# Attention's first norm and weight splits moved into the convolution's last steps, and finer waits on a stack's own rows

**Profiler page.** How to read it: one execution, slowest core, us unless ns; L and a number is a source line. 1 busy time by engine, 2 the same in 40 slices (tenths; PEclk the granted TensorE clock), 3 DMA queues, 4 the chain that set the end, 5 groups by cost and what they waited for, 6 DMA issues and landing times. The chain is left out here.

```text
span 2762.3 us, 82690 instructions
## 1 busy us (share of the span) xinstructions
PE 2532.5 (92%) x35488; PEld 1318.1 (48%) x35488; DVE 1855.5 (67%) x2359; ACT 1544.9 (56%) x2626; POOL 1486.1 (54%) x1137
## 2 busy tenths in 40 slices
PE   4899567999999999999999999988499999999999
PEld 3565234554554555555545555544144444444444
DVE  5887258888898898898888888885333333333332
ACT  2434035767676676676676677776344444444443
POOL 3555155778878887887788777777210101111010
PEclk9789788999999999999999999999799999999999
DMA  3121232113113113112131121110301101010100
GB/s 140 57 95 65 105 87 73 36 39 108 39 33 105 43 33 101 33 50 85 33 107 36 39 81 48 33 48 2 114 24 36 34 23 46 23 46 23 36 32 23
DMA packets 67534, 152.95 MB, mean 55 GB/s; under 512 B 13313, under 2 KB 17342, under 8 KB 67198
## 3 DMA queue, kind: packets, MB, share of 16 engines
q1 hardware_dynamic: 67198, 148.05, 16.8%
HBM read 59.17 MB, written 37.75 MB: 35 GB/s over the span
## 5 line engine op out<-in xcount | busy, mean ns | idle before, releaser
L1386 POOL TENSOR_TENSOR b_pair<-b_ex 128x512 f32<-128x512 f32 x768 | 981.4, 1303 | 311.7 <-ACT b_ex L1258 310.8
L1258 ACT ACTIVATE b_ex<-b_st 128x512 f32<-128x512 f32 x1536 | 870.1, 598 | 383.2 <-PE b_st L919 345.2
L1093 DVE TENSOR_REDUCE b_mxp<-b_mx 128x4 f32<-128x2048 f32 x384 | 877.0, 2284 | 134.8 <-PE b_mx L935 132.0
L919 PE MATMUL b_st<-b_qst,b_kst 97*32 97x256 f16 (+2 forms) x10944 | 558.7, 277 | 24.1 <-DMA b_qst<-b_shift 9.0
L1642 DVE TENSOR_TENSOR c_gs<-c_g,c_gs 128x512 f16<-128x512 f32 x192 | 133.8, 697 | 481.7 <-ACT c_gs L1715 481.7
L1563 PE MATMUL c_hid<-c_z,c_wi 128*128 128x512 f16 x1728 | 406.6, 381 | 11.3 <-DVE c_z L1635 11.3
L919 PEld LDWEIGHTS b_st<-b_qst,b_kst 97*32 97x32 f16 (+2 forms) x10944 | 247.2, 95 | 332.8 <-ACT b_ex L1258 178.2
L952 PE MATMUL b_pv<-b_ex,b_v 128*32 128x256 f32 x6144 | 403.4, 382 | 1.6 <-ACT b_pvs L1266 1.2
L1578 PE MATMUL c_acc<-c_gs,c_wo 128*128 128x512 f16 x1728 | 404.0, 379 | 0.0
L1711 ACT ACTIVATE c_g<-c_hid,c_bias 128x512 f32<-128x512 f32 x192 | 131.4, 685 | 363.5 <-PE c_hid L1563 363.3
L1563 PEld LDWEIGHTS c_hid<-c_z,c_wi 128*128 128x128 f16 x1728 | 169.6, 98 | 228.5 <-issue 20.7
(11 more groups left out here) (169 smaller groups left out, 2795.8 us busy)
## 6 DMA issues: line engine op xcount, KB each, us to landing
a_x<-in_x SPq DMA_DIRECT2D x8, 1536.0 KB, 9.2
after_conv<-a_x SPq DMA_DIRECT2D x24, 512.0 KB, 2.6
b_xl<-after_conv SPq DMA_DIRECT2D x8, 1536.0 KB, 9.9
b_qst<-b_staged0q SPq DMA_DIRECT2D x192, 64.0 KB, 2.4
b_kst<-b_staged0k SPq DMA_DIRECT2D x192, 64.0 KB, 2.0
b_v<-b_vstaged SPq DMA_DIRECT2D x24, 512.0 KB, 3.5
b_xr<-after_conv SPq DMA_DIRECT2D x8, 1536.0 KB, 7.7
after_attention<-b_xr SPq DMA_DIRECT2D x8, 1536.0 KB, 5.9
```

The source lines that it names most:

```text
L919: last = nc.tensor.matmul(st[n % NST][c:c + tile, j * QUERIES:(j + 1) * QUERIES], kst[g][0:depth, s, kt * P + c:kt * P + c + tile], qst[g] ...
L1093: nc.vector.reduce_max(mxp[x % 2][:, w // 2, :, w % 2], mx[:, :, :], AX_X).then_inc(mx_taken, 1)
L1258: nc.scalar.activation(ex[u % 2][e][s][:, :], st[n % NST][:, :], ACT.Exp, scale=SCALE).then_inc(exp_ready, 1)
L1386: nc.gpsimd.tensor_tensor(pair[u % 2][s][:, :], ex[u % 2][0][s][:, :], ex[u % 2][1][s][:, :], ALU.add).then_inc(pair_ready, 1)
```

**Starting point.**

- median of 3 runs: 2761.72 us (2760.1 to 2765.17)
- the profiled execution's own time; its span: 2764.13 us; 2762.3 us
- mean granted clock of TensorE: 0.964 of full speed
- busy: PE, VectorE, ScalarE, GpSimd: 92%, 67%, 56%, 54% of the span
- exponentials (L1258), 1536 of 128 x 512: 870.1 us busy, 598 ns each

**Computes.**

```python
x = x + conv(group_norm(x))      # 1x1 over [channels, 28 local correlations] -> 384 channels
t = to_tokens(x)                 # [8, 1024, 384]
t = t + attention(layer_norm(t)) # 12 heads of 32: softmax(q k^T / sqrt(32)) v, then Wo and bo
t = t + ffn(layer_norm(t))       # 384 -> 1536, exact gelu, -> 384
```

**Patch.** Buffers, semaphores and constants that convolution and attention both use go into one object, `Shared`, which outlives the convolution. The convolution's steps load image 0 of its own output and attention's weights (SyncE, step 5) and image 1 (step 6), split the weights (steps 6 and 7), and normalise and split image 0 (steps 6 to 8), in buffers that the convolution no longer needs. In step 7 the selection of the last image stands ahead of the convolve of image 6. In every step the sums of squares are folded by halves, and the residuals of the correlations stand ahead of the next features on VectorE. Attention's prologue begins with the projections. The count of stacking DMAs of a group is kept by three semaphores (own rows, other rows, v) in place of one: a wave waits for own rows, the scores for the others, the values for v. In the prologue own rows are issued ahead of the others, the waves stand beside projections 6 to 13 in place of 10 to 17, and group 2 is stacked during the first units.

```diff
 
+class Shared:
+
+
...
+        self.first_x = N.sb("first_x", [P, KC, NPIX])
+        self.next_x = N.sb("next_x", [P, KC, NPIX])
+        self.z = N.sb("z", [P, KC, NPIX])
+        self.sums = N.sb("sums", [P, NPIX])
+        self.turned = N.sb("turned", [P, NPIX])
...
+    def halves_of_z(self):
+
+        flat = self.z[:, :, :].rearrange("p k n -> p (k n)").bitcast(F16)
+        return [flat[:, s * KC * NPIX:(s + 1) * KC * NPIX].rearrange("p (k n) -> p k n", k=KC)
+                for s in range(2)]
...
+        stage_w = S.weights[:, KC * NPIX:KC * (NPIX + C)]
+        stage_c = S.weights[0:NC + 1, KC * (NPIX + C):KC * (NPIX + C) + C]
-        x = [N.sb(f"x{p}", [P, KC, NPIX]) for p in range(NX)]
+        first, then = n_images % NX, (n_images + 1) % NX
+        x = [{first: S.first_x, then: S.next_x}.get(p) or N.sb(f"x{p}", [P, KC, NPIX]) for p in range(NX)]
+        f = [S.weights[:, 0:KC * NPIX].rearrange("p (k n) -> p k n", k=KC), N.sb("f1", [P, KC, NPIX])]
+        sq = S.z
+        sqs = S.sums
...
-                if real(s) and real(s + 3):
-                    if s + 3 >= NX:
-                        sp.wait_ge(stored[(s + 3) % NX], dmas(s + 3 - NX, KC))
-                    load(s + 3)
                 if real(s - 1):
...
+                if real(s) and real(s + 3):
+                    if s + 3 >= NX:
+                        sp.wait_ge(stored[(s + 3) % NX], dmas(s + 3 - NX, KC))
+                    load(s + 3)
+                if s + 3 == n_images:
+                    sp.wait_ge(stored[first], dmas(n_images - NX, KC))
+                    sp.wait_ge(stored[0], dmas(0, KC))
+                    sp.dma_start(S.first_x[:, :, :], image_tile(out, 0)).then_inc(S.first_loaded, 16)
+                    for n, w in enumerate((w_q, w_k, w_v, w_o)):
+                        sp.dma_start(S.attention_stage(n).rearrange("p (k n) -> p k n", k=KC),
+                                     w.rearrange("(k p) n -> p k n", p=P)).then_inc(S.w_loaded[n], 16)
+                    sp.dma_start(S.bo[:, :], b_o).then_inc(S.b_loaded, 16)
+                if s + 2 == n_images:
+                    sp.wait_ge(stored[then], dmas(n_images + 1 - NX, KC))
+                    sp.wait_ge(stored[1], dmas(1, KC))
+                    sp.dma_start(S.next_x[:, :, :], image_tile(out, 1)).then_inc(S.x_loaded, 16)
...
             def squared_norms(i):
-                pe.wait_ge(folded, 2 * i + 2)
                 wait(pe, norm_ready, 2 * i)
                 for h in range(HALVES):
+                    pe.wait_ge(folded, 4 * i + 2 * h + 2)
                     nc.tensor.matmul(stat[:, half(h)], ones[:, :], sqs[:, half(h)],
                                      start=True, stop=True).then_inc(ssq_ready, 1)
+
+            def mean(h):
+                pe.wait_ge(S.mean_set, 1)
+                pe.wait_ge(norm_ready, 2 * n_images)
+                pe.wait_ge(S.x_folded, 2 * h + 2)
+                nc.tensor.matmul(stat[:, half(h)], S.mean_w[:, :], sqs[:, half(h)], start=True, stop=True
+                                 ).then_inc(S.mean_ready, 1)
+
+            def var(h):
+                pe.wait_ge(S.centred, KC * (h + 1))
+                pe.wait_ge(S.sq_folded, 2 * h + 2)
+                nc.tensor.matmul(stat[:, half(h)], S.mean_w[:, :], sqs[:, half(h)], start=True, stop=True
+                                 ).then_inc(S.var_ready, 1)
...
+                    if i == n_images - 2 and n in (3, 5):
+                        var(n // 2 - 1)
...
+                if s == n_images - 1:
+                    for h in range(HALVES):
+                        mean(h)
+                    select(s)
...
-                if real(s):
-                    wait(pe, chi_ready, CHIGH * s)
-                    wait(pe, clo_ready, CHUNKS * s)
+                if real(s) and s < n_images - 1:
                     select(s)
...
+            def weight_low(n):
+                dve.wait_ge(S.w_high, n + 1)
+                h, l = (t[:, :, :].rearrange("p k n -> p (k n)") for t in ws[n])
+                nc.vector.scalar_tensor_tensor(l, S.attention_stage(n), WSCALE, h, ALU.mult, ALU.subtract
+                                               ).then_inc(S.w_low, 1)
+
+            def centre(h):
+                dve.wait_ge(S.mean_ready, h + 1)
+                for k in range(KC):
+                    nc.vector.tensor_tensor(S.first_x[:, k, half(h)], S.first_x[:, k, half(h)],
+                                            stat[:, half(h)], ALU.subtract).then_inc(S.centred, 1)
+
+            def turn_var(h):
+                dve.wait_ge(S.var_ready, h + 1)
...
+            def beside_last(s, n):
+
+                if s == n_images - 1 and n == 3:
+                    turn_var(0)
+                if s == n_images - 1 and n == 5:
+                    turn_inverse(0)
+                    normalise(0)
+                    turn_var(1)
+                if s == n_images and n == 0:
+                    z_low(0)
+                if s == n_images and n == 1:
+                    turn_inverse(1)
+                    normalise(1)
+                if s == n_images and n == 2:
+                    z_low(1)
...
             def step(s, p):
                 if real(s):
                     wait(dve, corr_ready, s)
                     keep_shifts(s, 0)
+                if s == n_images - 1:
+                    weight_low(2)
+                    weight_low(3)
...
+                if s == n_images - 1:
+                    for h in range(HALVES):
+                        centre(h)
+                    correlation_low(s, p)
                 for n in range(EV):
                     if real(s - 1):
                         evict(s - 1, n)
+                    beside_last(s, n)
                     if real(s + 1) and n < KC:
                         unit_features(s + 1, 1 - p, n)
...
+                if s == n_images - 2:
+                    weight_low(0)
+                    weight_low(1)
+                if real(s) and s < n_images - 1:
+                    correlation_low(s, p)
                 if real(s + 2):
                     features(s + 2, p)
-                if real(s):
-                    correlation_low(s, p)
...
+            def square(h):
+                act.wait_ge(fn_ready, KC * n_images)
+                for k in range(KC):
+                    act.wait_ge(S.centred, KC * h + k + 1)
+                    wait(act, S.sq_folded, 2 * h + max(k - 1, 0))
+                    into = sqs[:, half(h)] if k == 0 else square_scratch
+                    nc.scalar.activation(into, S.first_x[:, k, half(h)], ACT.Square).then_inc(S.squared, 1)
...
+                if s == n_images - 2:
+                    act.wait_ge(flo_ready, KC * (n_images - 1))
+                    act.wait_ge(set_up, SETUP)
+                    for n in range(4):
+                        act.wait_ge(S.w_loaded[n], 16)
+                        nc.scalar.activation(ws[n][0][:, :, :].rearrange("p k n -> p (k n)"),
+                                             S.attention_stage(n), ACT.Copy, scale=WSCALE
+                                             ).then_inc(S.w_high, 1)
+                if s == n_images - 1:
+                    square(0)
                 if real(s):
...
+                if s == n_images - 1:
+                    square(1)
+                    z_high(0)
+                    z_high(1)
...
+                if s == n_images - 2:
+                    for h in range(HALVES):
+                        fold_x(h)
+                if s == n_images - 1:
+                    for h in range(HALVES):
+                        fold_square(h)
+                    for h in range(HALVES):
+                        invert(h)
...
+                    for h in range(HALVES):
+                        pool.wait_ge(squared, KC * (s + 2) + 2)
+                        nc.gpsimd.tensor_tensor(sqs[:, half(h)], sq[:, 0, half(h)], sq[:, 1, half(h)], ALU.add
+                                                ).then_inc(folded, 1)
+                        pool.wait_ge(folded, 4 * (s + 2) + 2 * h + 1)
+                        pool.wait_ge(squared, KC * (s + 3))
+                        nc.gpsimd.tensor_tensor(sqs[:, half(h)], sqs[:, half(h)], sq[:, 2, half(h)], ALU.add
+                                                ).then_inc(folded, 1)
...
+            def own(g, part, h):
+                rows = slice(h * HEAD, (h + 1) * HEAD)
+                sp.dma_start((qst, kst)[part][g][rows, h, :], staged[g % 2][part][0][rows, :]
+                             ).then_inc(own_stacked[g], 16)
+
+            def others(g, part, h):
+                low, high = [r for r in range(4) if r != h and r != (0 if h == HG - 1 else HG - 1)]
+                for r, s in ((low, 1 - part), (high, part)):
+                    sp.dma_start((qst, kst)[part][g][r * HEAD:(r + 1) * HEAD, h, :],
+                                 staged[g % 2][part][s][h * HEAD:(h + 1) * HEAD, :]
+                                 ).then_inc(others_stacked[g], 16)
+
```

(232 more changed lines are left out.)

136 lines of the change are left out of this document (43 added, 93 removed).

**After the run.** The kernel now needs 1.4% less time.

The changed kernel took 2724.11 us (median of four runs, 2719.81 to 2727.45) against 2762.34 us for the kernel before beside it: 38.2 us less, a ratio of 0.9857 with a 95% interval of 0.9844 to 0.9869. The profiled execution took 2723.35 us, its span 2721.6 us.

The account below looks back on a forecast made before the run. The prediction took the chain from the convolution's last output to the first attention scores as what counts. Minus 35, plus 1 and minus 10 us made minus 44 us: 2718 us, range 2706 to 2733.

Parts of the forecast that it names:

- The step that the first projection follows the convolution's end at once: Convolution's last eviction to first projection: the 39.8 us between them shrink to some 5 us, minus 35 us.
- The step that the convolution itself loses 1 us: Convolution: variance products and moved pieces between convolve steps cost plus 1 us, at most plus 7; last shifts start no earlier.
- The step that 18 projections and the stacks take 51 us instead of 61.8: First projection to first scores: SyncE's stack issues, 0.7 us each, set the pace; 51 us instead of 61.8, minus 10 us.
- The feared slowing of the exponentials in the shared buffers: Attention's exponentials, 870.1 us in all: if 6% slower at shared addresses, plus 52 us, about 2770 us; chance of slower 0.02.
- The convolution's term: Convolution up to its last eviction: added work between convolve steps costs plus 1 us, at most plus 7.
- the projections' term: Stretch from first projection to first scores, 18 projections with stacking: 51 us instead of 61.8, minus 10 us.

**Why the prediction was right, and where its terms were off.**

The time was forecast at 2718 us, 44 us less than before; it came out at 2724.11 us, 38.2 us less. The main cause of the measured outcome: attention's norm of image 0, the loads and the weight splits no longer stand between the convolution's last eviction and the first projection. That stretch fell from 39.1 to 3.7 us, and with the convolution's part of the change alone, the prologue's old order kept, the kernel took 2727.86 us, 36.2 us less than the kernel before.

- The step that the first projection follows the convolution's end at once, minus 35 us, was right: minus 35.4. The moved work found room in stretches where its engines had stood idle: from 260 to 320 us VectorE is busy for 37.0 of 60 us, where it was for 22.5. The largest idle stretch, PE's wait for the last image's shifted rows, is still there, 10.7 us long.
- The step that the convolution itself loses 1 us was wrong in sign: it ended 2.8 us sooner. The forecast said that selecting the last image earlier could not start its shifts sooner, since SyncE first has to issue the stores of the image before. It overlooked that the shifts had gone at 303.8 although the last eviction of those stores began at 299.2; in between they waited for the selected rows. With the selection ahead they follow the stores at 301.1. With the selection put behind the convolve again, the shifts went at 303.5 and the last eviction came at 329.0 instead of 326.1 us. That is where it was before (328.9), so the moved work and the residuals moved ahead of the features, which the forecast counted as nothing, together cost the convolution nothing in that execution.
- The step that 18 projections and the stacks take 51 us instead of 61.8, minus 10 us (10.8 by its own two figures), was the one that failed: they took 60.5, and 61.7 before. The forecast summed SyncE's issues, 0.7 us each, and placed the landing of the values of group 1 about 50 us after the first projection; they landed after 59.4. It left out a wait inside that list: ahead of the shift rows SyncE waits for the memsets of all constant rows, and the change had moved the last group's memsets behind the power of image 1's norm on GpSimd. SyncE issued nothing for 10.4 us, and sixteen stacking DMAs and the values, which needed no memset, stood behind the wait. With these moved ahead of it, and nothing else, the first scores came at 384.8 instead of 391.1 and the kernel took 2717.08 us. That is 54.0 us after the first projection, not 51: with SyncE free, the projections with their waves end last, and SyncE paces the prologue no longer. By the trace alone, its list was forecast well: without the wait the values were issued some 43 us after the first projection and landed, at the 3.4 us that such a DMA took, some 47 us after it.
- The finer waits are not worthless: in the kernel before, whose memsets end early, they alone brought the first scores 55.1 us after the first projection instead of 61.7, though only 3.9 us of time. First scores moved forward by 38.3 us with the convolution's part alone, by 7.4 with the finer waits alone, by 39.4 with both as made, and by 45.6 with both and the wait for the memsets out of the way: in the first scores the parts add up once SyncE isn't held. In time they don't: 36.2 and 3.9 us against 46.9. The finer waits alone give part back later, where PE waits 4.7 us for maxima that VectorE takes only after normalising image 1.
- The feared slowing of the exponentials in the shared buffers did not come: 598 ns each before and after.

The convolution's term was off by 3.8 us in favour, the projections' term by nearly 9 us against; the first covered part of the second, which was luck. The terms as measured, with 1.6 us after the first scores, add up to 41.0 us in the two profiled executions; the medians differ by 38.2, and the 2.8 between lie within the spread of the executions (2719.81 to 2727.45 us).

**What to carry to other kernels.**

When a stage begins with work that needs only early results of the stage before it, do that work inside the earlier stage's idle stretches, in its dead buffers: here the convolution's part of the change was worth 36.2 us of 2764, with the same work to do. In a queue that issues in order, sum its waits as well as its issues: for each wait ask which of the entries behind it need it, and put those that don't ahead. When a list of small tasks is reordered on one engine (here memsets behind a power), look up who waits for the last of them.

**What the runs showed of the hardware.**

On GpSimd a memset's time went by the elements in a partition and not by the size: 32 partitions of 1024 took 0.94 us, one partition of 1024 the same, and one partition of 3072 took 2.65 us, the longest of a group's four. The power of a 128 x 16 tile took 2.9 us, more than any of them.

Issuing many small DMAs was dear: SyncE spent mostly 0.6 to 0.75 us on each 64 KB DMA (eight in 5.0 to 6.0 us), a third of the 2.0 us from issue to landing. It did not go by bytes: in the changed kernel the DMA of the values at 386.5 us, 512 KB, and the load of an image behind it, 1536 KB, took 0.59 us each to issue. The Trainium skill, "DMA: Bandwidth & Descriptors", section "Issuing engines are not separate DMA queues", calls the time to initiate a DMA usually small relative to the DMA itself; for DMAs of 64 KB, where it is a third, the trace does not agree.

PE's granted clock fell after waits. In the kernel before, the last two projections, of the values, came after PE had waited 5.6 and 3.6 us; they took 3.3 and 4.0 us, and the granted clock from 418 to 430 us was 0.64 of full speed, between its levels of 1.2 and 2.4 GHz. In the changed kernel PE waited no longer than 1.8 us between the projections; the same two took 2.2 us each, at a granted clock of 1.00 from 378 to 384 us.
